# Fused two-layer decoder: a new merge of the four lanes' steps on each engine

**Profiler page.** One profiled execution on the slowest core, in us unless ns is written; L12 is line 12 of the kernel. 1 busy time (PEld: TensorE's weight loads), 2 busy tenths in 40 slices (PEclk: granted clock), 3 DMA queues, 4 the chain that ended last, 5 costly groups with the idle time before them and its releaser, 6 DMA issues. The chain is left out here.

```text
span 1661.8 us, 31738 instructions
## 1 busy us (share of the span) xinstructions
PE 1480.6 (89%) x12461; PEld 970.1 (58%) x12482; DVE 1181.7 (71%) x2103; ACT 953.1 (57%) x1701; POOL 225.3 (14%) x233
## 2 busy tenths in 40 slices
PE   7698689989999978999999896998999988789988
PEld 4256355656665655656576473655676655466656
DVE  6957998655486899855647789877546778886552
ACT  3286556655446856664645775565644685647552
POOL 7001100011220111001221111000121111100000
PEclk9598899999999989999999999999999999999999
DMA  8510033331221011422123011332213101142200
GB/s 264 153 34 2 1 99 103 97 124 61 62 71 52 2 45 46 144 81 89 33 77 96 8 46 38 100 96 88 65 32 103 52 2 46 45 134 68 68 7 20
DMA packets 115075, 114.36 MB, mean 69 GB/s; under 512 B 9842, under 2 KB 100722, under 8 KB 114930
## 3 DMA queue, kind: packets, MB, share of 16 engines
q1 hardware_dynamic: 114610, 111.28, 21.3%
q10 hardware_dynamic: 320, 1.05, 0.3%
HBM read 68.91 MB, written 42.99 MB: 67 GB/s over the span
## 5 line engine op out<-in xcount | busy, mean ns | idle before, releaser
L1170 DVE TENSOR_REDUCE nm<-psum 128x4 f16<-128x1024 f32 x384 | 452.9, 1224 | 98.6 <-PE psum L767 97.5
L1005 ACT ACTIVATE PB<-psum 128x1024 f32<-128x1024 f32 x288 | 287.8, 1026 | 97.7 <-PE psum L786 96.4
L1347 POOL TENSOR_TENSOR XO<-XO,row_b 128x512 f32<-128x512 f32 x80 | 102.6, 1294 | 931.5 <-ACT YX L976 929.1
L804 PE MATMUL psum<-PB,V 128*32 128x256 f32 x2304 | 206.5, 390 | 10.0 <-ACT PB L1005 6.7
L767 PE MATMUL psum<-QK 48*128 48x256 f16 x1536 | 142.4, 285 | 39.5 <-DVE nm L1170 23.0
L786 PE MATMUL psum<-QK 49*128 49x256 f16 x1536 | 136.6, 276 | 17.6 <-ACT PB L1005 5.1
L767 PEld LDWEIGHTS psum<-QK 48*128 48x128 f16 x1536 | 57.6, 96 | 114.2 <-DVE nm L1170 46.9
L930 PE MATMUL psum<-YX,W 128*128 128x256 f32 x512 | 123.0, 389 | 0.0
L804 PEld LDWEIGHTS psum<-PB,V 128*32 128x32 f32 x2304 | 79.2, 110 | 71.2 <-issue 22.7
L786 PEld LDWEIGHTS psum<-QK 49*128 49x128 f16 x1536 | 54.4, 95 | 110.4 <-issue 50.2
L938 PE MATMUL psum<-W,PB 128*128 128x256 f32 x512 | 118.4, 386 | 0.0
(11 more groups left out here) (171 smaller groups left out, 2692.8 us busy)
## 6 DMA issues: line engine op xcount, KB each, us to landing
QK<-heads_dram SPq DMA_DIRECT2D x96, 512.0 KB, 3.8
heads_dram<-U SPq DMA_DIRECT2D x288, 128.0 KB, 2.0
XO<-in_x SPq DMA_DIRECT2D x16, 256.0 KB, 3.2
YX<-in_ctx SPq DMA_DIRECT2D x16, 256.0 KB, 3.5
out<-XO SPq DMA_DIRECT2D x16, 256.0 KB, 2.2
W<-in_w SPq DMA_DIRECT2D x2, 1024.0 KB, 6.9
heads_dram<-PB ACTq DMA_DIRECT2D x4, 256.0 KB, 9.0
W_gu<-in_w_down SPq DMA_DIRECT2D x1, 1024.0 KB, 5.7
```

The lines of the kernel that those rows point to most:

```text
L804: ins = pe.matmul(b[SLOT * j:SLOT * j + SLOT, at:at + TOK], value(L, t, PAIRS * e + u, HEADS, HD, SLOT), src, start=(t == 0), stop=(t == T ...
L1005: act.activation(weights_of(L, unit), b[:, 0:1024], ACT.Exp, scale=HD ** -0.5)\
L1170: dve.tensor_reduce(nm[L][:, :, :, unit].rearrange("p t e -> p e t"), b[:, 0:1024].rearrange("p (e t k) -> p e t k", e=2, t=TT), AX.X, ALU ...
L1347: pool.tensor_tensor(stream(L, it), stream(L, it), row_b[:, occ:occ + 1, :].to_broadcast([P, TT, DIM]), ALU.add).then_inc(xb_ready[L], 1)
```

**Old kernel.**

- time, median of 3 runs: 1668.3 us (1663.75 to 1668.38)
- the profiled execution's own time: 1663.62 us
- its span: 1661.8 us
- TensorE, matmuls: 1480.6 us, 89%
- TensorE, weight loads (beside the matmuls): 970.1 us, 58%
- VectorE: 1181.7 us, 71%
- ScalarE: 953.1 us, 57%
- GpSimd: 225.3 us, 14%
- mean granted clock of TensorE: 0.965
- DMA, mean: 69 GB/s

**Computes.**

```python
x = layernorm(x + self_attention(x, L0_attn_w_qkv, L0_attn_w_proj) + b)      # rotary, 16 heads of 16
x = layernorm(x + gated_mix(x, ctx, ctx, Wi, Wf))   # 8 heads of 32, decays from cumulated gates, below
x = layernorm(x + ffn(x, w_gate, w_up, w_down))     # ternary weights, rounded activations, relu(g)^2 * u
x = layernorm(x + self_attention(x, L1_attn_w_qkv, L1_attn_w_proj) + b)      # 16 heads of 16
x = layernorm(x + cross_attention(x, ctx, ctx, wq, wk, wv, proj_w))          # 16 heads of 16
x = layernorm(x + relu(x @ W1 + b1) @ W2 + b2)

# attention:  softmax((q @ k.T) * scale) @ v, per head, then @ w_proj
# gated mix:
csum   = cumsum(log_sigmoid(gate_in @ Wf.T + bf))
Dtilde = where(mask, csum[:, :, None] - csum[:, None, :], -inf) + itilde[..., None, :]
D      = exp(Dtilde - max(Dtilde))
C      = (q @ k.T) * D / TAU
H      = (C @ v) / (maximum(abs(sum(C)), exp(-max_d)) + 1e-6)      # then a norm per head
# quantized layer:  act_quant(x) @ weight_quant(w).T
```

**Change tried.** All five strings of `TURNS` and the string `PLACES` are replaced. Nothing else is: each lane's list of steps, the instructions of each step, the buffers, the waits that a step makes and the number of bank uses are those of before. The new strings come from a scheduler that was given a distance between the lanes for each lane and stage. What follows is the start and the end of each string (each line between quotes holds up to 100 turns), and the start of the banks.

```diff
 TURNS = {
     "pe": (
-        "0002012211321000133422121333300000000222222022112111121133310303330300032001102220032202033202202333"
...
-        "0332022331123231222113222131222131223321112311121112113212121212121111211"),
+        "0010002102210131223113433220000000000011011110010100322001203202101202211103111230103112020133000001"
...
+        "0033202210220322223022312333121321233301333203332330323032321320233330330"),
     "act": (
-        "0201130010422121233330221000000300211002220220233302222033333323310132110131112000301231020322201333"
...
-        "322022021333321111112111112211222122111112311"),
+        "0012000311242211332000000000301003011011110110121010221000002010122201022122220311111120331022021233"
...
+        "122311113303322333333330032232202310203333330"),
     "dve": (
-        "0022201140303422111333000000022022222211111111333333334444000223200330022133210132302113203020311202"
...
-        "22331112223111"),
+        "0012210004321344311220000000044111111141223223202220033300330010031010033011020112112002210121201121"
...
+        "33311222333000"),
     "pool": (
-        "0202220011333332203011110230011330321123210020003332022112233010011323320110212332331110000023102333"
-        "22122300111003312223110021011132232000132003303333222001111130222231130201031133022303222111"),
+        "0022211033030032110112210320113332230000110302223111220330012231313102122003331122333010022000111102"
+        "22300113330113322221003203311313022000211111122003232223330001112030023213133332233110122203"),
     "sp": (
-        "1024033000022222113111333024134440000333230222111310200033120332224301101112000030230233333112222231"
...
-        "3013322301221110310000002323330332312222231211111100000333322221011310002133330222123111201213"),
+        "4220011300002121110224443313332443000011110221223333201100011322202313233001200000312110111222223133"
...
+        "3330112222103201333300100031111122032232221333332300001111012222003333211010132212233033231230"),
 }
...
 PLACES = (
-    "5567152616512764503756052317026150630636364124027626416420466260620472460346204652062420654101246462"
...
+    "0370561470504236002135674620316136242314616310631504205752064402407240726244607471526424062402640726"
...
```

More of the change, by code:

```diff
@@ L179 @@
-        "1311301130131222201222313322112111313211012023311330212103312002232102012132301300011112221102112102"
-        "3033003330130030121002202003220000300231211101001200201333122313331122023230322213332332133133113321"
-        "3220303113321223122020122003200132111120112211001213000011110030210032030310330313022200333033303332"
-        "0332022331123231222113222131222131223321112311121112113212121212121111211"),
-    "act": (
-        "0201130010422121233330221000000300211002220220233302222033333323310132110131112000301231020322201333"
[L185 to L196, removed]
-        "322022021333321111112111112211222122111112311"),
@@ L198 @@
-    "dve": (
-        "0022201140303422111333000000022022222211111111333333334444000223200330022133210132302113203020311202"
[L200 to L208, removed]
-        "22331112223111"),
+        "0010002102210131223113433220000000000011011110010100322001203202101202211103111230103112020133000001"
@@ new lines @@
+        "2001003102202213213222121321111120331120110021200233301332330222223322032230101321131100021103030310"
+        "1013333302322103323320300120230100012011001021120032332133001130321230110212112312121332132111132332"
+        "1322233212213222302300022220331323330032031211033311310001332223301223002002021021103223011201221211"
+        "0212021323213330200000120200101200001333211130010331211113003332303322300311032113200323112223111230"
+        "0002100120133100230320301110333011210211103331120212203012001033122002310102212022133201133223121123"
@@ new lines @@
+        "1112333210330130320331023300322022322303010121112203223010201203130003301331121232033233220031000231"
+        "0000120011011100001202111232033031113111321123221322111122313330210001202233302220322303220233200122"
+        "2201123001002033210030133310333103123202230333301113000032220311101121021130012220122210222010123231"
+        "1212123031211110332111320023000223301333312333122033122300230103200230101230100132220130111030331021"
+        "1011233330000322133211301002100120012230322032213231331222321211132123301000231102033323302102212313"
@@ new lines @@
+        "3201303032322220320120030031313331331100103310232312211210032320002010010100110111000020232333021330"
+        "1121321112311221110231022111120013022300220122102223223320002222111200100030211323300110301320211210"
+        "3111233130233310000033211333122312333130130013030022002221322322111223311233011121033212300111203320"
+        "0323330222331233311222031112030110000320003002230303033303332033331220211312201112011231000110031032"
+        "1031001220332221022133122223121111123311211023101002203303332033320223222131101310221322101232330103"
@@ new lines @@
+        "0131033313020200023232033221003230001000102110012011220130331331100130321131121221312232213111131023"
+        "3032132212233232223022013211022223133112333113332100233113011033332213110112011232100231000021002012"
+        "0033202210220322223022312333121321233301333203332330323032321320233330330"),
+    "act": (
+        "0012000311242211332000000000301003011011110110121010221000002010122201022122220311111120331022021233"
+        "3003333122210233221300101321130123213311123333221033203002200300300200023230231203011330110310111113"
+        "3131211312221222122122232222333332332320333300033310000003121113002320121221102212211022100200000120"
+        "0200110123111133211133333332232313120103022233230000002203310030301111033013101110331110002300122122"
+        "1012102221211220021311023333023033120332330031221202230101302112033211221333312311221033220030002000"
+        "0002033000123110123203203111111131313111333132112222222220222022020300200203320330033033313303033310"
+        "1130000130311111211001222022212220012102211112121112112232323313332333303220300023220000330200310311"
+        "0130313011011303030011331310020122220122021201122221130211303202330112332003322203313013100322132322"
+        "1303213331312313021212111030223000030000000023022302330132011113111131113111123212231222012222232000"
+        "2220002000220001011113110333301130300003311333132313313300300122022212222021112112111231122333212333"
+        "2223333320230000003220003020320033333003333310111011103111100110020122120221202122120232111103311203"
+        "1202103213303320333122232101032120110323123320131323311222330220300020030023000032221303130110331011"
+        "1111331133111320102122122222222322223333323332133231131333111113011131003000010002001202221220222022"
+        "122311113303322333333330032232202310203333330"),
@@ new lines @@
+    "dve": (
+        "0012210004321344311220000000044111111141223223202220033300330010031010033011020112112002210121201121"
+        "3200013100232120100302302123013123321313132112313132010233000223232202223323111333131333130002022012"
+        "0200112111113222332232223300330333120012200001033030001110000011113212213312112111222122030302203333"
+        "2202231300331130011330333010120100212010221010321113003211220000321230002010222111332332113121113103"
+        "1203030302223032222213232211133310000103330030333312211222112111022220303333222302003011100030320332"
+        "1121330111300000011112212231223113211222200022033033222333001300133103033033113201002210022101201113"
+        "0002131232102000233021332100202113321123321131111110312330002220330222322302021211001031000331332221"
+        "1121231313231130322202022223313330031100000330333301112331020021110001012112121123112332220003332332"
+        "2320223022330033130013130033101101200112210101212112020311223030122132300102023213000020213312312311"
+        "3113131302203302023223222220331311133133013333001102122111211200200333223023222132213130330033332221"
+        "33311222333000"),
@@ L215 @@
-        "1211110000303333222020001111231330322220311010100203301023231333222122311111210000033332222101311200"
-        "3013322301221110310000002323330332312222231211111100000333322221011310002133330222123111201213"),
+        "4220011300002121110224443313332443000011110221223333201100011322202313233001200000312110111222223133"
+        "3333230000110111222200003332311110232221033033200001011113221102223223133332330000011112222100002113"
+        "3330112222103201333300100031111122032232221333332300001111012222003333211010132212233033231230"),
@@ L235 @@
-    "4060536202266306562124624024074121520425137163062540127035302362405376420402476420642047460224602560"
-    "3062403406470426450250724063502365160136527042635206434530572062426037407254203620613573160257503730"
-    "6204647200462152064036051426126043451750741735143027315352507"
+    "0370561470504236002135674620316136242314616310631504205752064402407240726244607471526424062402640726"
```

(17 more changed lines are left out.)

**Predicted.** The prediction took TensorE to set the time, busy for 1480.6 of 1661.8 us. Its terms: 1668 - 32 - 6 (idle time won back) + 10 (longer start and end) = 1640 us, 8 times in 10 between 1595 and 1688.

**Outcome.** The kernel now needs 2.8% less time.

| | before | after |
|---|---|---|
| time, median | 1668.3 us (4 runs) | 1620.4 us (4 runs, 1618.6 to 1622.2) |
| ratio | | 0.9719, 95% interval 0.9698 to 0.974 |
| span of the profiled execution | 1661.8 us | 1620.4 us |
| TensorE without a matmul (span less PE) | 181.2 us | 155.2 us |
| mean granted clock of TensorE | 0.965 | 0.969 |

A forecast was written before the change was run, and what follows sets the result against it.

The forecast's parts named there:

- the 181 us in which TensorE had no matmul: TensorE's idle time: 47 us in the first 200 us, about 126 from 200 to 1600, 8 in the last 62.
- lanes that stand further apart: Lanes meeting in VectorE-heavy stages (row maximum, hidden-layer passes) leave TensorE short; further apart, VectorE's stages would mix with TensorE's.
- the chain of waits: The chain that ended last names almost nothing but TensorE's matmuls, taken as a sign that TensorE sets the time.
- the middle of the run: Four windows led by VectorE idle TensorE by 64 us; half, 32 us, comes back, and 6 from windows beside them.
- a longer start and end: The last lane starts and ends later, each engine closing with two lanes nearly as before; 10 us charged.
- The sums stay: No instruction is removed, so busy sums stay (TensorE 1480.6 us, VectorE 1181.7, ScalarE 953.1); only TensorE's idle time can move.
- lanes a quarter of a batch apart: With four lanes an even quarter of a batch apart, all 100 us windows would be alike, unlike the 400 us period.
- The strongest way to the other side: Fixed engine sequences and banks miss real durations, so engines stand while another lane is ready: 1690 us; slower given 0.28.

**Why the prediction was right, and where its terms were off.**

- **The direction and the range were right; the cause it named is shown only in part.** The prediction took the 181 us in which TensorE had no matmul as the only thing to win, and expected some of it back from lanes that stand further apart, so that VectorE's stages mix with TensorE's. The kernel went from 1668.3 to 1620.4 us; idle time fell from 181.2 to 155.2 us. The forecast was 1640 us, from 1595 to 1688. That greater distance is what did it, no run shows. The prediction's reading of the chain of waits was thin too: the chain that the page of before shows covers only the last 5% of the span.

```profile
PE 4%; DVE 1%; ACT 0%; issue 0%; DVEq 0%; ACTq 0%
```

- **The main cause is the new order of the lanes' steps on the engines, and not the banks.** With the banks of both kernels chosen by one common rule (the bank that has been free for longest) and the sequences untouched, the old sequences took 1693.5 us and the new ones 1644.9 us: 48.6 us apart, ratio 0.971, like the change itself at 0.972. The order acts in two ways that the traces show: TensorE is idle for 26.0 us less, and its matmul time, for the same matmuls, is 15.4 us shorter.

- **The gain was sized wrongly, 28 us forecast and 48 us measured, and its terms missed in opposite directions.** The spans of the profiled executions lie 41.4 us apart, and this is how they divide. For the middle of the run the prediction took back 38 us; from 200 to 1500 us idle time fell by 19.9 us (120.0 to 100.2), half of that. For a longer start and end it charged 10 us; in the first 200 us idle time grew by 0.6 us, and behind 1500 us it fell by 6.7 (14.5 to 7.8). Matmul time it left as it was; that fell by 15.4 us. So 1640 us came as near as it did in part by luck: the middle counted double stands in for a matmul time that was left out.

- **The start was a gain and not a cost, and it came mostly through the clock.** The four lanes had been 49 us wide at the hidden layer of batch 0 and now are 107 us wide, and by the stores of batch 0 the new kernel is 20 us ahead, of 41 at the end. In the first 500 us idle time fell by only 6.3 us; the mean granted clock rose there from 0.93 to 0.96, by estimate 15 us less lost. Behind 500 us the clock gave about half of that back, by the totals of the next item. From 100 to 200 us it rose from 0.88 to 0.98. With the banks of both kernels chosen by the common rule it was 0.91 and 0.94 in the same 500 us. No extra time at the end shows: the last store starts at 1617.9 us instead of 1658.8.

- **"The sums stay" held for the work, not for TensorE's matmul time.** Counting idle time alone left out more than a third of the 41.4 us. Part of it is the clock: a mean granted clock of 0.965 over 1661.8 us is 58 us lost, 0.969 over 1620.4 us is 50 us. So by this estimate the clock explains at most 8 of the 15.4 us, and where the rest comes from stays open. The Trainium skill, "TensorE: Matmul & The Clock Gate", Part 1, says that the engine is throttled by default and that activity releases it, between 1.2 and 2.4 GHz. The traces agree in the large: the clock is 0.969 at 155 us idle (the kernel after), 0.965 at 181 (before), 0.930 at 258 and 0.912 at 327 (two merges made anew by a simple scheduler, 1791.0 and 1905.1 us). But the sum of idle time alone doesn't set it: a kernel with the old order in batch 0 and the new one behind it had 0.960 at 170 us idle.

- **The picture of lanes a quarter of a batch apart did not come true.** The lanes stand 25 to 50 us apart at the hidden layer, not 100, and the profile keeps its period of 400 us with TensorE at 84 to 86 of 100 in its worst window.

- **Distance alone isn't what was bought.** Merges made again by one simple scheduler, with banks by the common rule, took 1791.0 us at the old distances, 1773.8 us at the new ones, 1801.4 us with the lanes evenly 33 us apart (as wide in the trace as after the change) and 1905.1 us with 40 us. At nearly unchanged distances and with the same bank rule the local order alone made 1693.5 or 1791.0 us. For batch 0 there is support for distance: with its lanes pulled together the re-made merge of the new kernel took 1798.3 us instead of 1773.8, all of it lost within batch 0. But the local order changed with it, and between two re-made merges that are both narrow there the local order makes 21 us in batch 0.

- **How the 48 us divide between distance and local order stays open.** In time, about 20 us come by the end of batch 0 and the rest behind it, but the halves don't bring that alone: with the new order in batch 0 and the old one behind it the kernel took 1661.9 us, the other way round 1651.8 us, against 1666.2 us for the kernel before. Each has a joint between the halves that may cost something itself. The new order also rounds the weights earlier (VectorE's last such pass over them starts at 61.9 us instead of 88.8), and no run moves that alone.

- **The strongest way to the other side was a real one.** The prediction named a merge that doesn't meet the real durations, at 1690 us. The change didn't fall into it; the merges made again for this study came out at 1774 to 1905 us. That this is why, and not some other fault of their local order, is not shown.

**What to carry to other kernels.**

In a kernel with fixed engine sequences, treat the merge as a tuned quantity of its own: here it moved the time between 1620 and 1905 us with every instruction kept. Read the lanes' distances from a line that each lane executes once per batch, and look at the first batch separately. When you add up what a new merge can win, count the idle time and the granted clock, stretch by stretch. Judge a new merge on the chip: one made anew from the timeline of the kernel before, by taking each lane's steps in the order of their recorded starts, was 97.5 us slower than the order it was made from, with banks by the same rule.

**What the runs showed of the hardware.**

- The choice of PSUM banks alone, with the same sequences, cost some 24 us in both kernels (1693.5 against 1669.3 us, and 1644.9 against the 1620.4 us of the change). The mean granted clock fell from 0.965 to 0.951 and from 0.969 to 0.961; what in the banks does it was not looked into.
- A matmul takes longer where the granted clock is at its lower level, half of the upper. In the kernel before, from 939.6 to 946.0 us, the clock is 0.50 and the matmuls of the attention probabilities with the values take 634 ns; from 950 to 965 us it is 1.00 and they take 379 ns.

```profile
939.60:946.00 6.40, 1.89 (x16) 0.60 (x16) 0.50 0.01 3
...
L804 PE MATMUL psum<-PB,V x16: 631/634/637, 944.1 to 945.4; 128*32 128x256 f32 x16
...
950.00:965.00 15.00, 2.14 (x32) 0.84 (x32) 1.00 0.01 2
...
L804 PE MATMUL psum<-PB,V x24: 379/379/405, 957.0 to 961.3; 128*32 128x256 f32 x24
```

- The merge of before made again at the old distances has 65 us more idle time of TensorE than the old sequences with banks by the same rule, and it took 97.5 us longer (1791.0 against 1693.5), not 65. Its matmul time is 35 us longer for the same matmuls, and its clock was 0.930 instead of 0.951, which over the spans (1789.4 and 1689.5 us) is 125 against 83 us lost. Counting the idle time alone would miss a third of this loss.
